# Edge gathers eight units ahead instead of six, with the wait for a free buffer at the pair's second gather

## The edit

The distance of the gathers goes from six units to eight. At a root the free-slot wait covers only the first of the two units to be gathered. For the second unit a wait of its own stands ahead of its two gathers, followed by an addition of one element into a new word `gap_col`, which nothing reads. Since slots 6 and 7 are now filled ahead of the loop, and share memory with a table used while the edges are prepared, one wait (`w_lo_ok`) is added ahead of the first gather.

```diff
+        gap_col = at("gap_col_t", [1, TURN // 2], F32, "edges", 6784)
...
             pool.wait_ge(mixG_sb, KD)
+            pool.wait_ge(w_lo_ok, SIDE_LO)
             for i in range(2):
                 pool.wait_ge(dst_out[i], 16 * N_DST[i])
-            AHEAD_UNITS = 6
+            AHEAD_UNITS = 8
...
-                roots(m, k, ahead + 2 - TURN)
+                roots(m, k, ahead + 1 - TURN)
                 for q in range(2):
                     if here(ahead + q, UNITS):
+                        if q and (not isinstance(m, int) or ahead + 2 - TURN > 0):
+                            pool.wait_ge(msg1n_sb, ahead + 2 - TURN)
+                            pool.tensor_tensor(gap_col[:, k // 2:k // 2 + 1], minus_half[0:1, 0:1], minus_half[0:1, 0:1], ALU.add)
                         gather((slot + q) % TURN)
```

## The computation

```python
xn = _layernorm(x, axis=-1)
hi, hj = h[ei], h[ej]                         # h = xn, e = (src, dst)
x = jnp.concatenate((hi, hj, d2), axis=-1)
msg = jax.nn.silu(x @ mW1 + mb1)
msg = _layer_norm(msg, ln_g, ln_b)
msg = jax.nn.silu(msg @ mW2 + mb2)
agg = jax.ops.segment_sum(msg, ei, num_segments=h.shape[0])
...
x = x + gnn + mix(xn)
x = x + ffn(_layernorm(x))                    # 8 experts, the best 2 for each token
```

## The kernel as it stood

| | |
|---|---|
| median of 3 executions | 1453.55 us (1449.7 to 1454.51) |
| profiled execution, its own time | 1452.85 us |
| its span in the profile | 1451.0 us |
| busy: TensorE matmul | 1297.3 us (89%) |
| busy: VectorE | 1142.1 us (79%) |
| busy: ScalarE | 923.5 us (64%) |
| busy: GpSimd | 880.5 us (61%) |
| gathers of the edge stage (L732) | 448, 444.8 us busy, mean 993 ns |
| powers of the edge stage (L719) | 112, 116.8 us busy, mean 1043 ns |

### Profiler output for the unedited kernel

The page is one execution under the profiler, slowest core; times in us unless marked ns, Lnnn a source line. Parts: engine busy times, 40 slices in busy tenths (PEclk is TensorE's granted clock), DMA queues, the critical chain, the costliest instruction groups (busy, mean ns, idle before and its releaser), DMA issues.

```text
span 1451.0 us, 32115 instructions
## 1 busy us (share of the span) xinstructions
PE 1297.3 (89%) x8815; PEld 1128.8 (78%) x8816; DVE 1142.1 (79%) x3430; ACT 923.5 (64%) x1848; POOL 880.5 (61%) x885
## 2 busy tenths in 40 slices
PE   2677899996999999999999999999998659999990
PEld 1466778786999999999999999999976546777770
DVE  6999778726999999999999999999944694444442
ACT  0877444424878888887888888878743525565560
POOL 2288773035877787777777878778600215666651
PEclk7599999996999999999999999999999978999996
DMA  3911100022333333333333333337840263444437
GB/s 119 193 34 45 29 13 22 1 68 75 104 101 102 107 102 101 98 111 100 99 104 107 98 103 104 105 99 92 87 175 0 91 239 61 69 67 67 69 53 279
DMA packets 71232, 133.94 MB, mean 92 GB/s; under 512 B 23097, under 2 KB 43839, under 8 KB 70666
## 3 DMA queue, kind: packets, MB, share of 16 engines
q0 software_dynamic: 36560, 77.33, 24.0%
q1 hardware_dynamic: 33832, 52.62, 11.8%
q10 hardware_dynamic: 780, 3.24, 0.6%
HBM read 107.71 MB, written 25.29 MB: 92 GB/s over the span
## 4 chain that ended last, share of the span: by engine, by line
PE 73%; DVE 15%; DMA 5%; issue 2%; ACT 2%; POOL 2%; DVEq 0%; ACTq 0%; POOLq 0%; SPq 0%
PE ps L1051 12%; PE ps L812 9%; PE ps L1149 7%; PE ps L1025 7%; PE ps L1024 7%; PE ps L1029 7%; PE ps L1041 6%; DVE place_val_t L1546 3%; DVE lane_hot_e_t L1541 2%; PE ps L1178 2%; PE ps L1177 2%; PE ps L1179 2%; DMA msg_t<-dst_table,stage_idx 2%; PE ps L1082 2%; PE ps L1113 2%
## 5 line engine op out<-in xcount | busy, mean ns | idle before, releaser
L732 POOL DMA_INDIRECT msg_t<-dst_table,stage_idx x448 | 444.8, 993 | 128.8 <-issue 126.7
L1024 PE MATMUL ps<-w_hi_t,msg1T_hi_t 128*128 128x256 f32 x896 | 252.6, 304 | 0.0
L1316 ACT ACTIVATE msg1n_t<-msg_t,nw_b,nw_y 128x256 f32<-128x256 f32 x448 | 242.4, 590 | 0.0
L1328 ACT ACTIVATE msg_t<-msg_t 128x512 f32<-128x512 f32 x224 | 141.6, 632 | 149.4 <-DVE msg_t L1710 149.4
L1025 PE MATMUL ps<-w_lo_t,msg1T_hi_t 128*128 128x256 f32 x896 | 234.3, 283 | 0.0
L1051 PE MATMUL ps<-msg_t,hot_t 128*125 128x256 f32 x896 | 230.3, 379 | 0.0
L1029 PE MATMUL ps<-w_hi_t,msg1T_lo_t 128*128 128x256 f32 x896 | 179.8, 282 | 0.0
L1025 PEld LDWEIGHTS ps<-w_lo_t,msg1T_hi_t 128*128 128x128 f32 x896 | 172.1, 192 | 0.0
L1024 PEld LDWEIGHTS ps<-w_hi_t,msg1T_hi_t 128*128 128x128 f32 x896 | 170.6, 190 | 0.0
L1705 DVE BATCH_NORM_STATS2 est<-msg_t 128x6 f32<-128x256 f32 x448 | 166.3, 413 | 1.2 <-ACT msg_t L1328 1.2
L1051 PEld LDWEIGHTS ps<-msg_t,hot_t 128*125 128x125 f32 x896 | 152.0, 187 | 13.8 <-ACT msg_t L1323 0.2
(11 more groups left out here) (366 smaller groups left out, 3005.7 us busy)
## 6 DMA issues: line engine op xcount, KB each, us to landing
near_rows<-row_list SPq DMA_DIRECT2D x44, 320.0 KB
w_sb_t<-in_L_ffn_W_dram SPq DMA_DIRECT2D x16, 512.0 KB, 9.1
msg_t<-dst_table,stage_idx POOLq DMA_INDIRECT x448
res_t<-in_x_dram SPq DMA_DIRECT2D x1, 3125.0 KB
total<-zero_chunks_t SPq DMA_DIRECT2D x1, 3125.0 KB, 25.5
dst_table<-dst_stage SPq DMA_DIRECT2D x25, 125.0 KB
xm_table<-xm_t POOLq DMA_DIRECT2D x5, 625.0 KB, 7.9
sum_a_t<-total SPq DMA_DIRECT2D x5, 625.0 KB, 10.7
```

The lines of the kernel that those rows point to most:

```text
L732: pool.indirect_dma_start(out=msg1[:, k, j, :], out_offset=None, in_=dst_table, in_offset=bass.IndirectOffsetOnAxis(stage_idx[:, G * k + j ...
L1024: pe.matmul(o[j], part(msg1T_hi, j, c), w2_hi[:, c, :], start=(c == 0), stop=False)
L1316: m = A(msg1n[:, (kl + 1) % 2, j, :], msg1[:, kk, j, :], ACT.Identity, bias=nw_b[:, kk, j:j + 1], scale=nw_y[:, kk, j:j + 1])
L1328: A(v, v, ACT.Silu).then_inc(msg1_sb, 1)
```

## Expected

TensorE was taken to set the pace, with GpSimd nearly full. Landings give 0 to minus 1.5 us, GpSimd past its slack plus 0 to 5 us; plus 1.5 us was taken on 1453.55 us: 1455 us, range 1449 to 1465 us.

## Measured

Change in run time: +0.77%.

The changed kernel takes 1464.17 us (median of ten executions) against 1452.04 us for the kernel before, timed beside it. The ratio is 1.0077, with a 95% interval from 1.0055 to 1.0098. It is slower by 0.8%. One of the ten executions took 2652.52 us; it counts in the median, is left out of the ratio, and isn't explained here. The other nine lie between 1458.34 and 1469.35 us, with 1463.03 us in their middle.

The account below looks back on a forecast made before the run.

Parts of the forecast that it names:

- the likeliest case: Whole kernel: time the same within 0.3%, forecast 1455 us against 1453.55 us, chance 0.57.
- TensorE sets the pace.: From 400 to 900 us TensorE is busy for all 500 us; a unit takes 3.21 us, a pair 6.42 us.
- The gathers are not late; at most 1.5 us is to be had.: VectorE waits for gathered rows only 5 times, 1.5 us in all; gathering two units earlier removes that at most.
- The addition nets 0 to 0.15 us a pair, about what GpSimd's slack holds.: On GpSimd the addition costs 0.1 to 0.25 us a pair, an earlier gather returns 0.11 us; slack 0.11 us.
- The root comes to wait for a later normalization, but GpSimd normally arrives at about that time anyway.: At GpSimd's root, the wait for a later ScalarE normalization was given no cost of its own.
- Strongest way to the other side: with the addition at 0.25 us net, GpSimd sets the pair's period.: GpSimd's pair period becomes 6.56 us, powers reach VectorE late; 100 pairs give 14 us, for 1467 us.

## Looking back

### Why the time came out 0.8% above, where the likeliest case was no change

The main cause: in the changed kernel the inverse square root that GpSimd computes for a pair of units (the power; the place where GpSimd computes it is the pair's root) ends too late for one pair in each turn of ten units, the one that VectorE uses at the turn's boundary: 0.03 us before the use instead of 1.37 us. It is late because the roots now wait for later normalized copies of ScalarE's, and the addition and a cast come on top. VectorE's sequencer passes the wait for that power before it reads the block numbers of the next ten units, a register load of 0.75 us. With the power late, the load starts behind the wait and VectorE stands still for 1.02 us instead of 0.69 us, and the operation that uses the power starts 0.17 us later. VectorE has at most 0.17 us to spare in a turn of 32.13 us, and hardly any of the delay was made up: the turn becomes 32.68 us, 0.55 us longer, of which the two delays are 0.50 us. TensorE feels it about 5 us behind the boundary, where it stands still for 0.32 us for ScalarE's normalized copy, and not at all in the kernel before. Over the 21 turns that were measured the edge stage grows by 10.2 us (from 676.54 to 686.76 us). With the reading alone put ahead of that wait, and GpSimd left as the change has it, the power came as late, the turn was 32.14 us and the kernel took 1452.11 us, 0.9993 of the kernel before (0.9976 to 1.0010). So the loss goes through the reading that stands behind the wait.

The prediction had 1455 us, 1.5 us over the kernel before, with a chance of 0.33 for slower. The measured 1464.17 us lies inside its range of 1449 to 1465 us by luck: the upper part of the range was there for a GpSimd that has more to do than fits in a pair's time, and that isn't what happened. Point by point:

- **"TensorE sets the pace."** True of the kernel before, but half of the picture. TensorE was busy for all of a turn's 32.13 us; VectorE was busy for 31.27 us and stood still for 0.69 us behind a register load. A second engine with 0.17 us of room in a turn was read past, and the delay that reached it cost time nearly in full.
- **"The gathers are not late; at most 1.5 us is to be had."** The mechanism was right, and the size slightly small. The last of the measured turns (about 1007 to 1041 us in the kernel before), where gathers landed late, took 34.0 us before and 32.3 us after, 1.7 us less. All kernels with gathers six units ahead took 33.5 to 34.3 us for it, all with seven or eight 32.1 to 32.5 us.
- **"The addition nets 0 to 0.15 us a pair, about what GpSimd's slack holds."** The cost was right. It takes 0.18 us, starts 0.02 us behind the gather, and the next gather starts 0.15 us behind it, where one took 0.30 us behind the gather: 0.18 + 0.02 + 0.15 - 0.30 = 0.05 us. Alone in the kernel before it gave a ratio of 1.0022 (1.0001 to 1.0044) and a turn of 32.16 us. The slack was read at the wrong place: the prediction counted GpSimd's wait for the variance, 0.11 us a pair, and not how long a power is done before VectorE uses it. With the addition alone the power at the boundary ended 0.29 us ahead instead of 1.37 us. In that run the gathers also took 1006 ns in the mean instead of 993 ns, another 0.05 us a pair, for a reason that stays open.
- **"The root comes to wait for a later normalization, but GpSimd normally arrives at about that time anyway."** This is the step that failed. Before, the powers started 0.33 to 0.96 us behind their variances (the operation of VectorE whose result they take); ScalarE's later copy comes about 1.5 us behind them. In the change the powers start 1.5 to 2.2 us behind. The boundary's own root doesn't wait for ScalarE (GpSimd is idle ahead of it for the 0.24 us behind the cast alone), but the roots four and three pairs earlier (k = 8 and 0 of the ten units) do, for 0.63 and 0.26 us in the median, and GpSimd doesn't catch up until the boundary's (k = 6). With the gathers at seven and eight units instead of eight and nine, which takes this wait off the root, makes the one ahead of the second unit's gathers a unit earlier, and leaves the rest, the turn was 32.13 us and the kernel took 1449.86 us, 0.9981 of before (0.9958 to 1.0003).
- **The cast's new place wasn't in the sum at all.** GpSimd casts the gathers' indices twice in a turn, at fixed buffer slots. With a distance of eight, this 0.20 us cast, and the 0.24 us behind it, stand ahead of the very power that VectorE wants at the boundary. The later wait alone in the kernel before gave a turn of 32.16 us; wait and addition together, casts in their old place, 32.23 us and a ratio of 1.0039 (1.0020 to 1.0059); the change, with the cast moved too, 32.68 us. Cast and distance moved together in these three runs. The power starts 2.23 us behind its variance in the change and 1.80 us in the kernel with wait and addition; these 0.43 us are the cast with the time behind it. In the changed kernel with the cast put behind the power, and a second addition with it, it was 1.80 us as well, but the turn fell to 32.53 us only, as another pair's power came late.
- **"Strongest way to the other side: with the addition at 0.25 us net, GpSimd sets the pair's period."** The direction was right, the mechanism wrong. GpSimd still waits for ScalarE in the change (18.2 us in 40 waits), and in the kernel with seven and eight units ahead it was busier (416.14 us of 500 instead of 403.29 us) without costing time, though it was all but full there: ahead of a power it was idle for 0.02 us in the median, or for 0.22 to 0.24 us behind a cast. It is the time at which one of its results comes that counts, not how much it has to do.

On the reading behind the wait, the Trainium skill bears: "Advanced Engine Details and Errata", section Sequencer and Instruction Queues, says that the sequencer pushes an engine instruction into a queue, where it waits for semaphore readiness. By that, the reading could start while the wait lasts. This case's trace differs at this place. The load started at 658.3, 0.1 us after the power had ended at 658.20, and it started 0.14 us behind the power's end in the median of this kernel and of the four others whose power ended 0.30 us or less ahead of its use, so the sequencer did not pass that wait; the measurement decides. In the kernel before, with the power ended at 652.43, the load started at 653.6, just ahead of the operation that uses the power.

What stays open: the ratios of the kernels with the later wait alone and with the addition alone (1.0027 and 1.0022) are larger than the 0.03 us of their median turn explain. A few turns grew by more: all 21 together grew by 2.0 us in each, 0.14% of the kernel, which their intervals hold. With wait and addition together they grew by 3.2 us (0.22%), and in the change by 10.2 us (0.70%). Why some turns are longer was not followed, nor which of the two later waits, at the root or ahead of the second unit's gathers, costs more in the change. The stretch ahead of the first measured turn took 361.8 to 370.3 us and the one behind the edge stage 388.7 to 393.3 us in the profiled executions with no pattern that follows the edits; the latter took 392.4 us before and 388.7 us after, which is why the profiled spans differ by 7.3 us and the edge stage by more.

### What to carry to other kernels

Before a helper engine's order is changed, look at when its results are used: list for each result how far ahead of its use it ends, and what the consumer's sequencer does right behind that wait. A control task such as a register load is better put ahead of a wait for another engine than behind it, where its inputs allow: here that gave back the whole loss. And when a prefetch distance changes, check what else is tied to the buffer slots: here a cast moved with them onto the one result that had no room.

### What the runs showed of the hardware that was not expected

- A load of block numbers into VectorE's registers takes 0.75 us in its queue, and it waited behind the semaphore wait that stands ahead of it: in five kernels it started 0.14 us in the median after the power had ended. Placed ahead of the wait, it overlapped with it.
- A one-element addition on GpSimd took 0.18 us, about as long as a cast of 128x8 (0.20 us). Between two gathers, most of it came back, as a gather started 0.15 us behind the addition and 0.30 us behind a gather.
- Near the end of the edge stage the DMA share was 0.87 to 0.94 while 91 to 94 GB/s were moved, against 0.35 to 0.36 and 101 to 103 GB/s from 400 to 900 us, in the kernels before, after and with seven and eight units ahead alike. With gathers seven or eight units ahead the last turn took 32.1 to 32.5 us, with six 33.5 to 34.3 us; what causes it was not tried.
